# Adding the last batch's constant row on VectorE instead of by a matmul, with the last stage reordered

### What is the reference?

```python
mod = (silu(c) @ wmod).reshape(4, 6, 1, -1)
sa, ca, ga, sb, cb, gb = (mod[:, i] for i in range(6))
...
h = layernorm(x) * (1 + ca) + sa
Q, K = elu(h @ Wq + bq) + 1, elu(h @ Wk + bk) + 1
KV, Ksum = sum(K * (h @ Wv + bv), axis=1), sum(K, axis=1)
V = Q * KV * (1 / (Q * Ksum + 1e-6))
x = x + ga * gelu(V @ Wo + bo)
h = layernorm(x) * (1 + cb) + sb
x = x + gb * (mx_quantize(h) @ mx_quantize(Wffn).T + bias)   # blocks of 32, 6-bit grid
```

### What does the change do?

The matmul that added the row goes for chunks 12 to 15, and with it `crow`, its split on ScalarE and VectorE (`const_high`, `const_low`) and their semaphores. VectorE adds the row in the projection's bank with `add_row`, as for the other batches, and the gelu waits for that. The sum that makes the row stays in `bo_b`; a new buffer, `spare`, takes the place that `bo_b` had as a temporary of the last batch's fourth tile. `centre` of the last batch waits for `v_ok` where it waited for `clo_ok`. ScalarE's, GpSimd's and VectorE's lists from chunk 10 on are written in a new order; TensorE's list stays.

```diff
 def attn(b, t):
...
                 for kb in range(KB):
                     last = product(bank[:, :], split3(d_hi[:, kb, k], d_lo[:, kb, k], wp_hi[:, kb, :], wp_lo[:, kb, :]),
-                                   start=kb == 0, stop=kb == KB - 1 and not by_matmul(b))
-                if by_matmul(b):
-                    if t == 0:
-                        pe.wait_ge(clo_ok, 1)
-                    last = pe.matmul(bank[:, :], sel[:, :], crow[:, :], start=False, stop=True)
+                                   start=kb == 0, stop=kb == KB - 1)
                 last.then_inc(o_done, 1)
...
-            def const_high():
-                act.wait_ge(c_ok, NB)
-                nc.scalar.activation(crow[:, :], ek[:, :], ACT.Identity).then_inc(chi_ok, 1)
...
 def gelu(b, t):
-                if by_matmul(b):
-                    act.wait_ge(o_done, TT * b + t + 1)
-                else:
-                    act.wait_ge(oc_ok, TT * b + t + 1)
+                act.wait_ge(oc_ok, TT * b + t + 1)
...
 def const_sum(m):
-                to = ek if m == NB - 1 else bo_b
-                nc.vector.tensor_tensor(to[:, :], tx_ps[:, :], bo_b[:, :], ALU.add).then_inc(c_ok, 1)
-
-            def const_low():
-                dve.wait_ge(chi_ok, 1)
-                nc.vector.tensor_tensor(crow[64:P, :], ek[64:P], crow[64:P, :].bitcast(f32), ALU.subtract).then_inc(clo_ok, 1)
+                nc.vector.tensor_tensor(bo_b[:, :], tx_ps[:, :], bo_b[:, :], ALU.add).then_inc(c_ok, 1)
```

VectorE's list where the last batch's projection begins, as an example of the order:

```diff
-            const_sum(3)
             newton_b(12, 2)
             newton_a(12, 3)
-            const_low()
+            const_sum(3)
             newton_b(12, 3)
-            q_grid(11, 0)
-            q_adaln(11, 1)
+            q_amax(11, 1)
             final(10, 2)
-            q_amax(11, 1)
+            q_scale(11, 1)
             q_adaln(11, 2)
-            q_scale(11, 1)
+            q_recip(11, 1)
             q_amax(11, 2)
+            add_row(12, 0)
+            q_grid(11, 1)
+            q_scale(11, 2)
+            q_adaln(11, 3)
             gate_bank(12, 0)
-            q_recip(11, 1)
+            add_row(12, 1)
             x2_add(12, 0)
...
```

More of the change, by code:

```diff
@@ L86, in adaln_block @@
         rows = sb("rows", [P, 5, D])
-        crow = sb("crow", [P, D], f32r)
+        spare = sb("spare", [P, D])
         bo_b = sb("bo_b", [P, D])
@@ L163, in adaln_block @@
             sem, ("q_mm", "qe_ok", "q_ok", "x_ok", "ln_ok", "dhi_ok", "tn_ok", "dlo_ok"))
-        wphi_ok, wplo_ok, c_mm, c_ok, chi_ok, clo_ok, oc_ok, bhi_ok, blo_ok = map(
-            sem, ("wphi_ok", "wplo_ok", "c_mm", "c_ok", "chi_ok", "clo_ok", "oc_ok", "bhi_ok", "blo_ok"))
+        wphi_ok, wplo_ok, c_mm, c_ok, oc_ok, bhi_ok, blo_ok = map(
+            sem, ("wphi_ok", "wplo_ok", "c_mm", "c_ok", "oc_ok", "bhi_ok", "blo_ok"))
         qn = [sem(f"qn{i}") for i in range(2)]
@@ L198, in h2t @@
             if last_batch(b) and b % 2 == 0:
-                return (misc[:, 2, :], misc[:, 3, :], ek[:, :], bo_b[:, :])[t]
+                return (misc[:, 2, :], misc[:, 3, :], ek[:, :], spare[:, :])[t]
             return h2[:, t, :]
@@ L209, in o_bank @@
             return kvq_ps[t - 1] if b == NCH - 1 and t >= 2 else ta_ps[t % 2]
-        def by_matmul(b):
-            return b // CB == NB - 1
         def f_ring(b, t):
@@ L908, in centre @@
                 if last_batch(b):
-                    act.wait_ge(clo_ok, 1)
+                    act.wait_ge(v_ok, KB * NCH)
                     act.wait_ge(xt_done, s + 1 - 2 * TT)
@@ L1124, in _ @@
             delta_high(12, 1)
+            exp_q(12, 3)
             xd_high(10, 3)
-            exp_q(12, 3)
             delta_high(12, 2)
             centre(11, 3)
+            delta_high(12, 3)
             squares(11, 3)
-            delta_high(12, 3)
-            const_high()
             nc.scalar.preload_act_table_set(GELU_SET)
@@ L1135, in _ @@
             centre(12, 0)
-            squares(12, 0)
-            centre(12, 1)
-            squares(12, 1)
             nc.scalar.preload_act_table_set(LN_EXP_SET)
             exp_q(13, 0)
+            squares(12, 0)
             nc.scalar.preload_act_table_set(GELU_SET)
@@ L1144, in _ @@
             exp_q(13, 1)
+            xd_high(11, 0)
             delta_high(13, 0)
-            xd_high(11, 0)
-            delta_high(13, 1)
             nc.scalar.preload_act_table_set(GELU_SET)
@@ L1152, in _ @@
             exp_q(13, 2)
+            delta_high(13, 1)
+            exp_q(13, 3)
+            xd_high(11, 2)
+            delta_high(13, 2)
+            centre(12, 1)
+            xd_high(11, 3)
+            squares(12, 1)
+            delta_high(13, 3)
             centre(12, 2)
             squares(12, 2)
[L1155 to L1158, removed]
+            xd_high(12, 0)
             centre(12, 3)
-            delta_high(13, 3)
+            squares(12, 3)
             bias_high()
-            xd_high(12, 0)
-            squares(12, 3)
             nc.scalar.preload_act_table_set(GELU_SET)
@@ L1170, in _ @@
             exp_q(14, 0)
+            centre(13, 1)
+            squares(13, 1)
+            exp_q(14, 1)
             nc.scalar.preload_act_table_set(GELU_SET)
             gelu(13, 2)
-            centre(13, 1)
-            squares(13, 1)
             nc.scalar.preload_act_table_set(LN_EXP_SET)
-            exp_q(14, 1)
             delta_high(14, 0)
+            xd_high(12, 1)
+            exp_q(14, 2)
+            delta_high(14, 1)
             nc.scalar.preload_act_table_set(GELU_SET)
             gelu(13, 3)
-            xd_high(12, 1)
+            centre(13, 2)
+            xd_high(12, 2)
             nc.scalar.preload_act_table_set(LN_EXP_SET)
-            exp_q(14, 2)
-            delta_high(14, 1)
-            centre(13, 2)
             exp_q(14, 3)
-            xd_high(12, 2)
+            xd_high(12, 3)
             delta_high(14, 2)
             squares(13, 2)
-            xd_high(12, 3)
             delta_high(14, 3)
+            xd_high(13, 0)
             centre(13, 3)
             squares(13, 3)
-            xd_high(13, 0)
             nc.scalar.preload_act_table_set(GELU_SET)
@@ L1197, in _ @@
             centre(14, 0)
-            squares(14, 0)
-            centre(14, 1)
             nc.scalar.preload_act_table_set(LN_EXP_SET)
             exp_q(15, 0)
+            squares(14, 0)
             nc.scalar.preload_act_table_set(GELU_SET)
             gelu(14, 2)
-            squares(14, 1)
             nc.scalar.preload_act_table_set(LN_EXP_SET)
@@ L1213, in _ @@
             delta_high(15, 1)
-            centre(14, 2)
+            centre(14, 1)
             exp_q(15, 3)
@@ L1217, in _ @@
             delta_high(15, 2)
-            squares(14, 2)
+            squares(14, 1)
             xd_high(13, 3)
             delta_high(15, 3)
+            centre(14, 2)
+            squares(14, 2)
+            xd_high(14, 0)
             centre(14, 3)
             squares(14, 3)
-            xd_high(14, 0)
             nc.scalar.preload_act_table_set(GELU_SET)
             gelu(15, 0)
-            gelu(15, 1)
             centre(15, 0)
             squares(15, 0)
+            gelu(15, 1)
+            gelu(15, 2)
+            xd_high(14, 1)
             centre(15, 1)
+            xd_high(14, 2)
             squares(15, 1)
-            gelu(15, 2)
+            centre(15, 2)
+            xd_high(14, 3)
+            squares(15, 2)
+            xd_high(15, 0)
             gelu(15, 3)
[L1233 to L1236, removed]
+            xd_high(15, 1)
             centre(15, 3)
             squares(15, 3)
-            xd_high(14, 3)
-            xd_high(15, 0)
-            xd_high(15, 1)
             xd_high(15, 2)
@@ L1353, in _ @@
             add_bias(10, 0)
+            dequant(10, 1)
             scale_row(10, 2)
-            dequant(10, 1)
             rstd_b(10, 2)
@@ L1374, in _ @@
             scale_row(11, 3)
+            dequant(11, 0)
             rstd_b(11, 3)
-            dequant(11, 0)
             add_bias(11, 0)
+            dequant(11, 1)
+            add_bias(11, 1)
             scale_row(12, 0)
-            dequant(11, 1)
-            rstd_b(12, 0)
-            add_bias(11, 1)
             dequant(11, 2)
             add_bias(11, 2)
+            rstd_b(12, 0)
             dequant(11, 3)
             add_bias(11, 3)
+            dequant(12, 0)
             scale_row(12, 1)
             rstd_b(12, 1)
-            dequant(12, 0)
             scale_row(12, 2)
@@ L1394, in _ @@
             scale_row(13, 0)
+            rstd_b(13, 0)
             dequant(12, 2)
-            rstd_b(13, 0)
-            dequant(12, 3)
             scale_row(13, 1)
             rstd_b(13, 1)
+            dequant(12, 3)
             dequant(13, 0)
-            dequant(13, 1)
             scale_row(13, 2)
             rstd_b(13, 2)
+            dequant(13, 1)
             scale_row(13, 3)
             rstd_b(13, 3)
+            scale_row(14, 0)
             dequant(13, 2)
             dequant(13, 3)
```

(253 more changed lines are left out.)

### What does the profiler show before the change?

One profiled execution on the slowest core, in us unless ns is written; L12 is line 12 of the kernel. 1 busy time (PEld: TensorE's weight loads), 2 busy tenths in 40 slices (PEclk: granted clock), 3 DMA queues, 4 the chain that ended last, 5 costly groups with the idle time before them and its releaser, 6 DMA issues.

```text
span 1003.0 us, 13538 instructions
## 1 busy us (share of the span) xinstructions
PE 983.6 (98%) x4524; PEld 793.3 (79%) x4524; DVE 806.4 (80%) x1593; ACT 620.8 (62%) x1046; POOL 389.1 (39%) x344
## 2 busy tenths in 40 slices
PE   6999999999999999999999999999999999999998
PEld 2567888888888888888888888888888787787877
DVE  5668759887969879796987879788787968898886
ACT  3324567656657566565756567475665867978961
POOL 0000332543607154370715436072543733542342
PEclk9999999999999999999999999999999999999999
DMA  8737564614334352363535134363414133274112
GB/s 303 295 126 272 212 232 151 241 35 143 136 116 168 116 177 77 135 231 116 169 116 171 39 140 166 137 252 116 162 39 172 60 117 127 82 252 147 53 54 84
DMA packets 47781, 148.79 MB, mean 148 GB/s; under 512 B 4680, under 2 KB 4680, under 8 KB 37984
## 3 DMA queue, kind: packets, MB, share of 16 engines
q1 hardware_dynamic: 47712, 147.93, 41.3%
HBM read 91.25 MB, written 56.66 MB: 147 GB/s over the span
## 4 chain that ended last, share of the span: by engine, by line
PE 84%; ACT 7%; DVE 4%; issue 3%; DMA 1%; POOL 1%; SPq 0%; ACTq 0%; DVEq 0%; POOLq 0%
PE kvq_ps L411 46%; PE o_ps L411 25%; PE ta_ps L411 3%; PE ta_ps L429 3%; PE tx_ps L515 2%; PE o_ps L548 2%; ACT xr L848 1%; ACT xr L851 1%; DMA wof<-wmod 1%; DMA xa<-x 1%; DVE hu_lo L1527 1%; ACT junk L924 1%; ACT lt L866 0%; ACT ta_ps L900 0%; DVE xr L1519 0%
## 5 line engine op out<-in xcount | busy, mean ns | idle before, releaser
L411 PE MATMUL kvq_ps<-hu_hi,w_hi 128*128 128x512 f32 x512 | 202.5, 395 | 0.3 <-DVE ek L1479 0.3
L411 PE MATMUL kvq_ps<-hu_lo,w_hi 128*128 128x512 f32 x512 | 199.8, 390 | 0.0
L411 PE MATMUL kvq_ps<-hu_hi,w_lo 128*128 128x512 f32 x512 | 199.4, 390 | 0.0
L1259 POOL TENSOR_TENSOR g<-g,rows 128x512 f32<-128x512 f32 x44 | 61.3, 1402 | 244.4 <-ACT g L900 244.4
L411 PEld LDWEIGHTS kvq_ps<-hu_lo,w_hi 128*128 128x128 f32 x512 | 96.1, 188 | 20.4
L411 PEld LDWEIGHTS kvq_ps<-hu_hi,w_hi 128*128 128x128 f32 x512 | 96.2, 188 | 20.0 <-DVE ek L1479 0.7
L411 PEld LDWEIGHTS kvq_ps<-hu_hi,w_lo 128*128 128x128 f32 x512 | 96.2, 188 | 19.1
L848 ACT ACTIVATE xr<-kvq_ps,b_all 128x512 f32<-128x512 f32 x64 | 44.0, 687 | 104.4 <-PE kvq_ps L411 104.3
L1270 POOL TENSOR_TENSOR h<-h,rows 128x512 f32<-128x512 f32 x56 | 76.8, 1371 | 75.9 <-ACT h L913 75.9
L411 PE MATMUL kvq_ps<-hq_hi,w_hi 128*128 128x512 f32 x256 | 101.1, 395 | 1.2 <-DVE xr L1502 0.9
L411 PE MATMUL kvq_ps<-hq_lo,w_hi 128*128 128x512 f32 x256 | 99.9, 390 | 0.0
(11 more groups left out here) (252 smaller groups left out, 2265.8 us busy)
## 6 DMA issues: line engine op xcount, KB each, us to landing
xa<-x SPq DMA_DIRECT2D x16, 1024.0 KB, 6.9
h_spill<-hu_hi SPq DMA_DIRECT2D x16, 1024.0 KB, 8.9
h_spill<-hu_lo SPq DMA_DIRECT2D x16, 1024.0 KB, 11.0
hq_hi<-h_spill SPq DMA_DIRECT2D x16, 1024.0 KB, 4.9
hq_lo<-h_spill SPq DMA_DIRECT2D x16, 1024.0 KB, 7.0
misc<-x SPq DMA_DIRECT2D x64, 256.0 KB, 2.7
out<-g SPq DMA_DIRECT2D x48, 256.0 KB, 2.0
rows<-mod_rows SPq DMA_DIRECT2D x16, 256.0 KB, 4.6
```

The lines of the kernel that those rows point to most:

```text
L411: last = pe.matmul(psum, a, b, start=start and m == 0, stop=stop and m == len(parts) - 1)
L1259: nc.gpsimd.tensor_tensor(gt(b)[:, t, :], gt(b)[:, t, :], rows[:, GA, :], ALU.mult).then_inc(gg_ok, 1)
```

### What were the times without the change?

| | before |
|---|---|
| median of 3 runs | 1004.44 us (1004.2 to 1006.62) |
| profiled execution, its own time | 1004.85 us |
| its span in the profile | 1003.0 us |
| PE busy | 983.6 us (98%) |
| DVE busy | 806.4 us (80%) |
| ACT busy | 620.8 us (62%) |
| POOL busy | 389.1 us (39%) |
| granted TensorE clock, mean | 0.998 |

### What was expected?

TensorE was taken to set the last stage's pace, only just, with VectorE expected to become pacemaker there after the change. The terms -3.5 - 0.7 + 3.3 + 1 + 0.7 = +0.8 us on 1004.44 gave 1005.3 us, range 1000.8 to 1010.

### What happened to the run time?

Run time stayed within half a per cent, up by 0.50%.

The changed kernel took 1010.02 us (median of 6 runs, 1007.69 to 1012.07), the kernel before beside it 1005.15 us: a ratio of 1.0050 with a 95% interval of 1.0041 to 1.0060, so 5 us slower. Timed again on another chip the ratio was 1.0056 (1.0040 to 1.0072). The profiled execution took 1009.87 us, with a span of 1007.9 us.

A forecast was written before the change was run, and what follows sets the result against it.

The forecast's parts named there:

- The step that failed: Last stage: sixteen additions, 2.8 us a chunk, were expected to make VectorE the pacemaker in two periods before the final stretch.
- 77.0 us for two periods: Chunk 13's to chunk 15's projection: VectorE's work of 73.0 us plus 4.0 us, half its idle time kept.
- 3.3 + 1 + 0.7 = 5.0 us: Losses: 3.3 us in two periods over what TensorE wants, about 1 us in the chunk before, 0.7 us in the final stretch.
- The matmul term: Last stage, TensorE: sixteen closing matmuls go, at 0.22 us each a gain of 3.5 us, about 0.9 us a chunk.
- The gain of 0.7 us from the split of the row: VectorE, ahead of the last projection operand TensorE waited 1.98 us for: the split goes, a gain of 0.69 us.
- The final stretch: After 961 us: VectorE has room, busy 28.68 of 38.70 us, but the first tile's path to the feed-forward lengthens 0.7 us.
- The rival that was named: All VectorE's idle time stays whatever the order: two periods take 81.1 us, kernel about 1009 us; chance of slower 0.35.

### Why was the prediction wrong?

The kernel became 5 us slower (1010.02 against 1005.15 us, ratio 1.0041 to 1.0060), where 1005.3 us and no change that counts were forecast.

**The main cause is the new order of the lists.** With the new lists but the row still added by the matmul, without a single addition on VectorE, the kernel took 1010.65 us (ratio 1.0063, 1.0039 to 1.0087), 6.2 us over the kernel before. With the matmul and the split left out as well it took 1007.55 us, 3.1 us less; and the changed kernel, with the additions, is by the ratios (1.0050 against 1.0030) 2.0 us over that. So the 5 us are 6.2 - 3.1 + 2.0 = 5.1 us, and the order is the largest term.

**The largest piece of it that was found is a transfer issued late.** The rewritten VectorE list has twelve calls between the gate and the residual addition of tile 3 of chunk 12, where there was one. SyncE's next load of x waits for it, 17.2 us in place of 11.5, and the load of chunk 14's operands stands behind that load in the same queue. TensorE, which reached chunk 13's projection at the same time as before, then stood 3.28 us. Issuing that one transfer ahead of the load of x, with every addition and all other lists as changed, brought the kernel to 1006.44 us, from a ratio of 1.0050 to 1.0019: 3.1 us by the medians, some 2 us among runs with the same mean clock of 1.000.

**The step that failed** was the one that turned VectorE's busy time into the whole loss and put the new order at nothing: additions of 2.8 us a chunk would make VectorE the pacemaker of the chunks before the final stretch, at 77.0 us for two periods, and cost 3.3 + 1 + 0.7 = 5.0 us in all. The runs show about 2 us for the additions and about 6 for the order. The two periods took 41.08 + 37.20 = 78.3 us, near that sum, but by luck: VectorE was busy in 67.6 of them, about as much as before (35.01 + 32.35 = 67.4 us), since other calls had left these stretches; in the final one it has 74 instructions in place of 63, of which only four are additions. Leaving the additions out, with the transfer early, took the time from about 1006.3 to about 1004.7 us among runs with a mean clock of 1.000 (1006.44 and 1006.77 us as medians, of which the second has more runs at a lower clock). The prediction summed busy time per period and had no term for what the reordered list releases, above all for SyncE's queue, though the full diff showed the residual addition moved.

**The matmul term was right.** Sixteen matmuls at 0.22 us were put at 3.5 us; TensorE's busy time fell by 3.9 us, chunk 15's projection took 10.9 us (963.91 to 974.79) in place of 11.8 (960.90 to 972.69), and in the new lists the kernel without matmul and split was 3.1 us faster than with them.

**The gain of 0.7 us from the split of the row wasn't there.** TensorE waited 2.68 us for the last operand of chunk 12's projection, against 1.98 before, and 1.6 us more ahead of the matmuls that make the row, with copies of chunk 10 and a quantizing step of chunk 11 standing ahead in the new lists. Putting these back, with the early transfer and an earlier last tile, took the 1.6 us wait away. The median hardly moved (1.0015 against 1.0019 with the early transfer alone), but at a lower mean clock, 0.998 against 1.000, so what it is worth isn't settled.

**The final stretch was put at 0.7 us longer, with room on VectorE.** It is 1.9 us longer (41.49 against 39.60 us) with 2.3 us of waits for GpSimd. The same 2.3 us stood there without additions, so they come from the lists; moving the last tile forward cut them to 1.5 us and brought no time that four runs show (1009.9 us).

**The rival that was named**, all of VectorE's idle time staying for 1009 us, came nearest, but not for its reason. VectorE's idle time in the two periods went from 8.1 to 78.3 - 67.6 = 10.7 us: it waited for others. But the rival named the additions as the load, "whatever the order", and the order with the late transfer was the larger part.

**What stays open.** Of the some 6 us of the new order the late transfer makes up 2 to 3; which calls hold the rest isn't settled. The kernel with the early transfer, the last tile forward and the calls ahead of chunk 12's projection put back is only 0.5 us over the kernel before at the same mean clock of 0.998. That points to the calls ahead of chunk 12, as the last tile alone brought nothing, but they weren't run apart. Why executions of one kernel differ in clock is open too. In the trace of the changed kernel the clock falls at about 849 us, ahead of the first addition (852.50 us) and of the moved transfer's early place (875 us), so neither of these edits made that fall.

### What carries over to other kernels?

When a change rewrites an in-order list, look for each moved instruction at what waits for it, first of all at DMA queues: here one load that waited for a buffer held back the transfer behind it, and one residual addition, written twelve calls behind its gate, cost 2 to 3 us. Ask it before adding up busy time: an engine busy in 85 to 91% of its stretch took 11 us of new work for about 2 us, while the new order cost some 6. To judge an operation moved together with an order, run both halves: the same additions put into the old lists by rule of thumb, without the matmul, took the kernel 15 us over the kernel before. And compare runs of the same mean clock: two medians 0.3 us apart hid some 1.6 us.

### What did the runs show of the hardware?

The same wait did not always cost the same clock. Behind the 2.68 us gap ahead of chunk 12's projection the changed kernel's matmuls started 0.23 us apart, and from 849.27 us on 0.43 us apart, the 1.2 GHz level (timeline, TensorE):

```profile
848.43 0.40 PE L407 MATMUL ta_ps<-wp_lo,hu_hi 128*128 128x512 f32 x1
848.67 0.39 PE L407 MATMUL ta_ps<-wp_hi,hu_hi 128*128 128x512 f32 x1
...
849.27 0.63 PE L407 MATMUL ta_ps<-wp_lo,hu_hi 128*128 128x512 f32 x1
849.70 0.63 PE L407 MATMUL ta_ps<-wp_hi,hu_hi 128*128 128x512 f32 x1
```

In the profiled execution of the kernel with the last tile moved, the same gap of 2.68 us was followed by full clock throughout. The windows of the projection's first 24 matmuls, in the changed kernel and in that one:

```profile
847.87:855.03 7.16, 7.16 (x24) 5.76 (x25) 5.13 (x13) 0.58 (x1) 1.16 (x1) 0.76 0.84 315
...
848.44:854.02 5.58, 5.58 (x24) 4.62 (x25) 5.14 (x13) 0.58 (x1) 1.16 (x1) 1.00 1.00 397
```

The granted clock is 0.76 in the first and 1.00 in the second. It is worth 7.16 - 5.58 = 1.6 us an execution, about a third of the effect under study. The runs' mean clock of 0.998 or 1.000 went with it in these two traces. In the trace of the kernel before the gap of 1.98 us was followed by the lower level too, and 41 of that kernel's 42 executions beside the experiments had a mean clock of 0.998.
